# ScalarE weighs the one-hots of a group before it copies the preceding group's sums out of PSUM

### What does this kernel compute?

```python
dk = silu(edge_attr @ Wdk.T + bdk)
dv = silu(edge_attr @ Wdv.T + bdv)
attn = sum(q[dst] * k[src] * dk, axis=1)
attn = silu(attn) * cosine_cutoff(edge_weight)
msg = v[src] * dv * attn[:, None]
agg = segment_sum(msg, dst, num_segments=N)
return x + agg @ Wo.T + bo
```

### What was edited?

In each turn of ScalarE `mark` (two waits, four one-hots) is issued before `copy_later` (two waits, one copy). No instruction is added or removed, and no wait is changed.

```diff
                 def turn(g, m, value, more=True):
                     gate(g, m)
+                    mark(g, m)
                     copy_later(g, m - 1, value)
-                    mark(g, m)
                     if more:
                         activate(g, m + 1, range(G))
```

### What did one profiled run look like?

One profiled execution on the slowest core, in us unless ns is written; L12 is line 12 of the kernel. 1 busy time (PEld: TensorE's weight loads), 2 busy tenths in 40 slices (PEclk: granted clock), 3 DMA queues, 4 the chain that ended last, 5 costly groups with the idle time before them and its releaser, 6 DMA issues. The chain is left out here.

```text
span 2021.5 us, 39424 instructions
## 1 busy us (share of the span) xinstructions
PE 1714.4 (85%) x8963; PEld 1018.7 (50%) x8964; DVE 1325.4 (66%) x3164; ACT 848.5 (42%) x1616; POOL 576.5 (29%) x567
## 2 busy tenths in 40 slices
PE   4656666599999979959958679999979999998998
PEld 2434444244655534435535346666646666656555
DVE  8877777534434421125778759999969999987323
ACT  2056666300011211112221148888868888875100
POOL 1000000201101100000011077777767777741000
PEclk8555555799999989979988879999989999999999
DMA  3000000684434453452211278888868888848300
GB/s 97 0 5 0 0 0 0 238 295 140 140 92 126 124 172 107 124 170 59 75 44 52 90 230 241 237 238 240 239 198 238 239 234 240 239 145 260 103 21 24
DMA packets 231906, 278.95 MB, mean 138 GB/s; under 512 B 79882, under 2 KB 195260, under 8 KB 231726
## 3 DMA queue, kind: packets, MB, share of 16 engines
q1 hardware_dynamic: 190477, 134.89, 23.1%
q0 software_dynamic: 41264, 142.11, 22.7%
HBM read 225.47 MB, written 51.43 MB: 137 GB/s over the span
## 5 line engine op out<-in xcount | busy, mean ns | idle before, releaser
L1733 POOL DMA_INDIRECT edge_kv<-kv,edges_src_row x440 | 486.8, 1106 | 144.0 <-issue 135.0
L1810 ACT ACTIVATE edge_d_kv<-edge_ps_d,third_d_scale 128x512 f32<-128x512 f32 x440 | 264.7, 681 | 11.4 <-PE edge_ps_d L1751 10.2
L1012 PE MATMUL layers_sums<-first_adj 128*128 128x512 f16 (+2 forms) x1200 | 231.0, 354 | 0.0
L1783 PE MATMUL edge_ps_m<-edge_message,edge_hot 128*128 128x256 f32 x880 | 218.0, 391 | 7.4
L1895 DVE SCALAR_TENSOR_TENSOR edge_prod<-edge_prod,edge_d_kv 128x256 f32<-128x256 f32 x440 | 188.0, 431 | 42.3 <-ACT edge_d_kv L1810 0.7
L637 ACT ACTIVATE first_adj<-build_part 128x1200 f32 x136 | 159.1, 1170 | 103.1 <-PE build_part L671 72.1
L1749 PE MATMUL edge_ps_d<-third_w_high,edge_attr 128*128 128x512 f16 x440 | 169.1, 384 | 17.7 <-issue 10.7
L1012 PEld LDWEIGHTS layers_sums<-first_adj 128*128 128x128 f16 x1200 | 117.4, 98 | 114.3 <-issue 7.2
L1783 PEld LDWEIGHTS edge_ps_m<-edge_message,edge_hot 128*128 128x128 f32 x880 | 152.6, 190 | 38.8 <-issue 0.3
L1750 PE MATMUL edge_ps_d<-third_w_low,edge_attr 128*128 128x512 f16 x440 | 169.0, 384 | 0.0
L1751 PE MATMUL edge_ps_d<-third_bias_parts,third_bias_row 128*128 128x512 f16 x440 | 168.8, 384 | 0.0
(11 more groups left out here) (339 smaller groups left out, 2505.3 us busy)
## 6 DMA issues: line engine op xcount, KB each, us to landing
adj_copy<-first_adj SPq DMA_DIRECT2D x5, 3200.0 KB
edge_dst_all<-dst_place SPq DMA_DIRECT2D x110, 128.0 KB
edge_attr<-attr_parts SPq DMA_DIRECT2D x440, 32.0 KB
first_tables<-attr_t POOLq DMA_DIRECT2D x32, 416.0 KB, 4.1
first_tables<-attr_t SPq DMA_DIRECT2D x64, 208.0 KB, 2.6
attr_parts<-first_tables SPq DMA_DIRECT2D x128, 104.0 KB, 2.5
ending_ring<-adj_copy SPq DMA_DIRECT2D x4, 3200.0 KB
edge_kv<-kv,edges_src_row POOLq DMA_INDIRECT x440
```

The lines of the kernel that those rows point to most:

```text
L1012: last = nc.tensor.matmul(sums[:, g % 2, h, 0:width(c)], parts(p, s)[:, part * D + h * P:part * D + (h + 1) * P], matrix(p, c, s), start=( ...
L1733: nc.gpsimd.indirect_dma_start(kv[:, step % (RING * G), :], None, io["kv"], bass.IndirectOffsetOnAxis(ap=src_row[:, step:step + 1], axis=0 ...
L1783: last = nc.tensor.matmul(to, hot[:, m % 2 * G + k, :], message[:, m % 2 * G + k, :], start=(k == 0), stop=True, skip_group_check=True)
L1810: nc.scalar.activation(d_kv[:, m % 2 * G + k, :], ps_d[:, k, :], ACT.Silu, scale=d_scale[:, 0:1]).then_inc(activated, 1)
```

### What were the times without the change?

| | |
|---|---|
| time, median of three | 2023.43 us (2017.8 to 2029.15) |
| profiled execution: time, span | 2023.18 us, 2021.5 us |
| busy: PE, DVE, ACT, POOL | 1714.4, 1325.4, 848.5, 576.5 us |
| mean granted TensorE clock | 0.887 |
| ACT, eviction to `d_kv` | 440 of 681 ns |
| ACT, weighted one-hot | 440 of 390 ns |
| ACT, copy of sums | 110 of 811 ns, 54.2 us idle before them, ended by DVE's add |
| DVE, message products | 110 of 1216 ns |

### What was expected?

The prediction took TensorE to bound the kernel, with VectorE and ScalarE close behind. It counted 0.35 us a turn for the late copy, times 110 groups 39 us, giving 2062 us within 2036 to 2088 us.

### Faster or slower?

The edit cost 2.4% of the run time.

The changed kernel takes 2070.35 us (median of four, 2062.95 to 2075.46) against 2024.74 us of the kernel before in the same set of runs: a ratio of 1.0238, 95% interval 1.0208 to 1.0267, so slower by some 46 us. The spans of the two profiled executions, 2021.5 and 2067.2 us, differ by 45.7 us.

What follows compares the result with a forecast made beforehand.

Steps and rivals of the forecast that it cites:

- predicted 0.35 us a turn: Edge loop: loss counted per turn from a range of 0.25 to 0.45 us; times 110 groups, 39 us.
- The step that the copy lands behind the moment at which TensorE could start the scatter: ScalarE to TensorE: copy, with 0.75 us to spare before, would end at 1348.2, 0.6 us behind TensorE's start of the scatter.
- The step that the copy's wait for the add turns into a wait of the same length for the weights: ScalarE behind the gate: the 0.87 us wait for the add becomes an equally long wait for the weights, so little is won.
- delay of the evictions by some 0.3 us: ScalarE behind the copy: evictions that began at 1347.89 would begin at 1348.2 at the earliest.
- The step that the delay closes a loop over two turns, through the picks, the pair and the scores: Copy, scatter, products, pick, pair, scores, weights, one-hots, copy: with slack in the picks, 0.25 to 0.45 us a turn is lost.
- the prediction's way to a faster kernel: Slack between picks and VectorE's pair swallows the later scatter; evictions start 0.1 us a turn sooner: 2012 us, faster's chance 0.04.
- TensorE as the bound: Edge loop: TensorE, busy 97.84 of 100 us and idle only 0.12 us in a turn of some 5.6 us, bounds the kernel.

### Why was the prediction right in time and direction, and wrong in three steps?

**The outcome.** Slower was forecast, by 39 us, at 2062 us within 2036 to 2088; the kernel went from 2024.74 to 2070.35 us. Time, range and direction held. The predicted 0.35 us a turn was 0.41 us. That it came so near was in part luck: two terms were wrong in opposite directions, as said below.

**The main cause.** In the edge loop ScalarE's own round sets the turn: four evictions, VectorE's last score, gate, then one-hots and copy, then the next evictions. Behind the gate ScalarE used to wait for VectorE's add and start the copy, 0.77 us after the gate's start; the weights were there when the copy was through. With the one-hots first it waits for the weights, which VectorE makes behind the add, and starts 1.18 us after the gate's start. These 0.41 us more are the 0.41 us by which a turn grew on average; ScalarE's idle time in the round rose from 129.5 to 175.2 us, and the span by the same 45.7 us.

**Its two parts.** With the one-hots ahead of the copy but the late copy made harmless, in two ways (TensorE taking the wait for the copy as its last one: 2046.94 us; only two of the four one-hots ahead of the copy: 2049.46 us), some 23 of the 46 us stay (0.24 of the 0.41 us in a turn of the profiled executions): this is the wait for the weights as such. The weights end 0.78 us after the gate's start and the one-hots start 0.22 us later, at 1.00 us, where the copy had started at 0.77 us. The other 23 us (0.17 us in a turn) come from the copy landing late: the scatter starts late, the add that reads its sums starts 0.32 us after the scatter's end, the least that is seen, instead of 0.96 us, and the weights behind the add end at 0.96 us instead of 0.79 us.

**The step that the copy lands behind the moment at which TensorE could start the scatter.** Right. TensorE's idle time ahead of the scatter rose from 11.8 to 49.5 us, of which the profile puts 28.7 us to the copy and only 6.1 us to the messages.

**The step that the copy's wait for the add turns into a wait of the same length for the weights.** This step failed. It was read from a single turn, in which ScalarE waited 0.87 us for the add, and that turn was not a usual one: VectorE idled 0.39 us ahead of its add there, against 0.07 us in the mean. Over the loop ScalarE idles 54.2 us ahead of 110 copies, 0.49 us each, and after the change 95.3 us ahead of the one-hots, 0.87 us each. The step also took 0.06 us from the weights' end to the first one-hot, where the runs show 0.21 us. The prediction named a delay of the evictions by some 0.3 us, but no term of its sum came from it, and so half of the loss, 0.24 us a turn, was counted as nothing. With only ScalarE's two waits for the one-hots' inputs moved ahead, and the copy still issued first, the kernel took 2087.21 us, the slowest of all. With the one-hots ahead of the copy as in the change, but weighted with the weights of the group before so that nothing has to be waited for (its sums are no longer those of the layer), it took 1997.51 us.

**The step that the delay closes a loop over two turns, through the picks, the pair and the scores.** The link was the wrong one, and its term too large: 0.25 to 0.45 us a turn were counted for the late copy, and 0.17 us were measured. The excess stood in for the 0.24 us of the wait for the weights that had been left out. VectorE does wait longer for the picks after the change (67.2 us ahead of its pair, 25.7 us before), but it waits 24.1 us in the slowest kernel of all (the one of 2087.21 us), and 29.3 us in that of 2049.46 us. The slack swallows the delay: after the change the first score starts 0.31 us after its eviction's end and not 0.06 us, but the last one starts 0.04 us after its own in both kernels, and it is the last one that the gate waits for. So the prediction's way to a faster kernel was right about the slack, and wrong about the evictions, which start 0.41 us later and not 0.1 us sooner. The late scatter acts through the add, inside one turn: with the change kept and VectorE making the weights ahead of the add, so that a late scatter can't delay them, the kernel took 2034.61 us.

**What bounded the loop.** This step failed too: the prediction named TensorE as the bound, by its 97.84 us of 100. But TensorE did the same work in a turn of 5.39 us, busy for 99.88 us of 100, in the kernel of 1997.51 us, where a turn of the kernel before took 5.64 us. The turn of every kernel but that one followed, to 0.03 us, the round of ScalarE, busy for 80.36 us of 100 in that stretch before the change. The Trainium skill, Perfetto Trace Analysis, Identifying the Most-Contended Engine, takes the engine with the highest occupancy as the one to work on first, and warns that for TensorE the share of busy matmul time is not a good measure of how close it is to its limit. The warning agrees with this case, where a share of 97.84 left 4% of the turn to be gained. The rule of the highest occupancy doesn't lead to ScalarE here, which is the least busy of the three.

**What stays open.** Two kernels in which VectorE makes the weights earlier stay 10 and 14 us above the kernel before: 2034.61 us with the weights ahead of the add, and 2037.95 us with the weights behind the add but ahead of the next group's unweighted one-hots. ScalarE's first start is 0.81 and 0.85 us after the gate's start there, against 0.77 us, which over 110 turns makes 4 and 9 us; the rest was not taken apart. The two parts of about 23 us each are of this kernel at this balance of engines, and no run keeps the late copy's part alone.

### What carries over to other kernels?

When two pieces of work on one engine change places, compare what each of them waits for, and when that is ready, over all turns and not in one: the engine had been using the copy to bridge the time until the weights came. A less busy engine can set the turn if its work and its waits form a closed round with another's; look for idle times that are the same in every turn (here the 0.59 us of ScalarE ahead of the gate), and test a suspected loop by cutting one link of it. A wait that grew together with the time may be only an effect: here VectorE's wait for the picks, 67 us after the change, stayed when 73 us of time went away, and was 24 us in the slowest kernel.

### What did the runs show that was not expected?

- The order of two waits ahead of the scatter's first matmul was worth 23 us. With the copy's wait first, as in the changed kernel, TensorE opened the scatter 0.43 us (median) after the copy's end; with it last, 0.14 us. The Trainium skill, Perfetto Trace Analysis, Sequencer-only Instruction (DRAIN, etc), describes a sequencer that waits, executes and updates a semaphore before it takes the next instruction; that fits with the tick (a semaphore increment that stands behind each wait) and the second wait being worked off only after the copy's event. In this kernel the wait whose event comes last belongs last.
- On ScalarE the first one-hot started 0.21 us (median) after the weights' end in each of the kernels that waited for them with nothing in between. With four waits and then the copy, the copy started 0.58 us (mean) after it; what of that is the further waits and what the registers of the copy's address, no run shows.
- The copy itself took 788 ns instead of 811 ns behind the one-hots, 2.5 us in all over the loop. It has no part in the outcome.
